# Cross-attention with feed-forward on one core: row maxima and constants in PSUM, a new order inside a step, an earlier feed-forward

## The diff under test

The row maxima of the scores are kept in PSUM from step 8 on, and so are the two constants by which `pss` and half of `kqe` are multiplied. The blocks of a step stand in a new order on all four engines. The feed-forward begins at step 66, not 68, and shares six steps with the attention; its up-projection and the transposed `h` exchange their PSUM banks, and some waits before its first products change with that.

```diff
-FFN_AT = NT + AT_O - AT_GU
+FFN_AT = NT + AT_X - AT_GU
...
+        c_psum = TPf[:, 16:16 + 2 * HG].rearrange("p (s h) -> p s h", s=2)
+        smax_ps = TPf[:, 0:2 * HG].rearrange("p (s h) -> p s h", s=2)
+        def smax_of(b, s):
+            return smax_sb[:, s, :] if isinstance(b, int) and b < 2 else smax_ps[:, s, :]
...
# loop of the last attention steps, all engines
-            for s in range(G):
-                step((FFN_AT + s) // G, (FFN_AT + s) % G)
-                ffn(0, s)
-            straight(ffn, G, 2 * G)
+            for s in range(2 * G):
+                if FFN_AT + s < NT + AT_E + 1:
+                    step((FFN_AT + s) // G, (FFN_AT + s) % G)
+                ffn(s // G, s % G)
...
# VectorE, step
-                    dve.tensor_scalar(pss[:, s, :], psm[:, s, :], 1.0 / P_SCALE, None, ALU.mult).then_inc(pss_ok, 1)
+                    if isinstance(b, int) and b < 2:
+                        dve.tensor_scalar(pss[:, s, :], psm[:, s, :], 1.0 / P_SCALE, None,
+                                          ALU.mult).then_inc(pss_ok, 1)
+                    else:
+                        dve.tensor_tensor(pss[:, s, :], psm[:, s, :], c_psum[:, 0, :], ALU.mult).then_inc(pss_ok, 1)
...
-                    dve.tensor_reduce(smax[:, s, :], heads(SB), axis=AX_X, op=ALU.max).then_inc(smax_ok, 1)
+                    dve.tensor_reduce(smax_of(b, s), heads(SB), axis=AX_X, op=ALU.max).then_inc(smax_ok, 1)
...
-                    dve.scalar_tensor_tensor(out=nbias[:, s, :], in0=smax[:, s, :], scalar=-1.0,
+                    dve.scalar_tensor_tensor(out=nbias[:, s, :], in0=smax_of(b, s), scalar=-1.0,
                                              in1=rkq[:, r, HG:2 * HG], op0=ALU.mult, op1=ALU.mult).then_inc(nb_ok, 1)
...
-                    dve.tensor_scalar(kqe[:, s, 0:HG], kss[:, s, :], epsk[:, 0:1], 2.0 ** -23,
-                                      ALU.add, ALU.mult).then_inc(kse_ok, 1)
+                        dve.scalar_tensor_tensor(out=kqe[:, s, 0:HG], in0=kss[:, s, :], scalar=epsk[:, 0:1],
+                                                 in1=c_psum[:, 1, :], op0=ALU.add, op1=ALU.mult).then_inc(kse_ok, 1)
+                if now(b, g) == 7:
+                    dve.memset(c_psum[:, 0, :], 1.0 / P_SCALE).then_inc(cst_ok, 1)
+                    dve.memset(c_psum[:, 1, :], 2.0 ** -23).then_inc(cst_ok, 1)
+                    dve.wait_ge(cst_ok, 2)
...
# feed-forward: up-projection and transposed h exchange banks (VectorE and ScalarE read accordingly)
-                    for banks, w in ((KQ, wgq), (SO, wuq)):
+                    for banks, w in ((KQ, wgq), (TM, wuq)):
...
-                        ins = te.transpose(TM[:, j * P:(j + 1) * P], hr[:, s, j * P:(j + 1) * P], ident_f[:, :])
+                        ins = te.transpose(SO[:, j * P:(j + 1) * P], hr[:, s, j * P:(j + 1) * P], ident_f[:, :])
...
# ScalarE, feed-forward, before the first Silu
+                    if now(b, g) == AT_GU:
+                        act.wait_ge(plo_ok, NT)
...
# TensorE, feed-forward, before the first gate product and the first transpose of h
-                    for s in (klo_ok, qlo_ok, exp_ok, olo_ok):
+                    for s in (klo_ok, qlo_ok, qse_ok, nb_ok):
                         te.wait_ge(s, NT)
                 if now(b, g) == AT_HT:
                     te.wait_ge(hlo_ok, B // 2)
-                    te.wait_ge(qse_ok, NT)
+                    for s in (exp_ok, olo_ok):
+                        te.wait_ge(s, NT)
```

More of the change, by code:

```diff
@@ L125, in build_program @@
         qshl = sb("qshl", [P, 2, 2, GW], F16)
-        smax = sb("smax", [P, 2, HG])
+        smax_sb = sb("smax", [P, 2, HG])
         nbias = sb("nbias", [P, 2, HG])
@@ L226, in build_program @@
         wmean = sb("wmean", [P, 3])
+        cst_ok = sem("cst_ok")
         winv = sb("winv", [P, F_CHUNKS])
@@ L471, in step @@
             def step(b, g):
+                if live(b, g, 0):
+                    s = g % 2
+                    need(pool, qsq_ok, b, g, 0)
+                    need(pool, ssq_ps, b, g, 0, 2)
+                    pool.tensor_tensor(qshl[:, s, 1, :], qsq[:, s, :], qshl[:, s, 0, :],
+                                       ALU.subtract).then_inc(qslo_ok, 1)
+                if now(b, g) == 2:
+                    roots(2, B // XB)
                 if live(b, g, AT_X):
@@ L477, in step @@
                                        ALU.mult).then_inc(pn_ok, 1)
[L478 to L489, removed]
+                if now(b, g) in range(1, 1 + B // XB):
+                    c_low(g - 1 if b == 0 else 3)
+                if now(b, g) == PREP_AT:
+                    ffn_roots(0)
                 if live(b, g, 0, NT + 1):
@@ L498, in step @@
                                        ALU.pow).then_inc(root_ok, 1)
[L499 to L504, removed]
+                if live(b, g, AT_X):
+                    s = (g - AT_X) % 2
+                    need(pool, phi_ok, b, g, AT_X)
+                    need_dma(pool, pT_in[s], b, g, AT_X, 2)
+                    pool.tensor_tensor(phl[:, s, 1, :], pn[:, s, :], phl[:, s, 0, :],
+                                       ALU.subtract).then_inc(plo_ok, 1)
             def ffn(b, g):
@@ L509, in ffn @@
                     pool.wait_ge(wc_ok, F_CHUNKS)
-                if now(b, g) == G:
+                if now(b, g) == G + 2:
                     ffn_roots(1)
@@ L568, in step @@
             def step(b, g):
+                split(now(b, g))
                 ln_high(now(b, g) - 1 if now(b, g) > 0 else None)
@@ L588, in step @@
                     copy_scaled(qhl[:, g, 0, :], QB, gcol[:, 0:1]).then_inc(qhi_ok, 1)
-                split(now(b, g))
                 if not isinstance(b, int) and g == 0:
@@ L595, in step @@
                                    scale=winv[:, bass.ds(b - 2, 1)], bias=roundc[:, 0:1]).then_inc(wr_ok, 1)
[L596 to L600, removed]
                 if live(b, g, 0):
@@ L609, in step @@
                     ins.then_inc(ksq_ok, 1)
-                A_out(now(b, g))
                 if now(b, g) in range(B // XB):
                     c_high(g)
+                if live(b, g, AT_O):
+                    s = (g - AT_O) % 2
+                    need(act, o_ps, b, g, AT_O)
+                    need(act, e_ps, b, g, AT_O, 2)
+                    act.activation(ohl[:, s, 0, :], OB, ACT.Copy, scale=O_SHIFT).then_inc(ohi_ok, 1)
+                A_out(now(b, g))
                 if now(b, g) in range(3, 7):
@@ L632, in ffn @@
                     need(act, f_y, b, g, AT_HT + 1, 2)
-                    act.activation(hqT[:, s, :, :], TM[:, :].rearrange("p (j n) -> p j n", j=FJ), ACT.Identity,
+                    act.activation(hqT[:, s, :, :], SO[:, :].rearrange("p (j n) -> p j n", j=FJ), ACT.Identity,
                                    bias=nroundc[:, 0:1]).then_inc(f_hT, 1)
@@ L773, in step @@
             def step(b, g):
+                if now(b, g) in (5, 6, 7):
+                    dve.wait_ge(ffn_in, 48)
+                    dve.tensor_reduce(absum[:, g - 1:g], stage[:, (g - 1) * 2048:g * 2048], axis=AX_X,
+                                      op=ALU.add, apply_absolute_value=True).then_inc(wsum_ok, 1)
+                ln_low(now(b, g) - 1 if now(b, g) > 0 else None)
                 if now(b, g) == 0:
                     layernorm(XB, 2 * XB)
+                if now(b, g) == PREP_AT:
+                    variances(ln_parts[0])
                 if live(b, g, AT_X):
@@ L785, in step @@
                                       ALU.add, ALU.mult).then_inc(qse_ok, 1)
[L786 to L792, removed]
                 if now(b, g) == 3:
@@ L799, in step @@
                                              in1=As[:, 0, hg, :], op0=ALU.mult, op1=ALU.subtract).then_inc(A_lo, 1)
[L800 to L807, removed]
-                    dve.tensor_reduce(smax[:, s, :], heads(SB), axis=AX_X, op=ALU.max).then_inc(smax_ok, 1)
[L809 to L819, removed]
-                    dve.scalar_tensor_tensor(out=nbias[:, s, :], in0=smax[:, s, :], scalar=-1.0,
-                                             in1=rkq[:, r, HG:2 * HG], op0=ALU.mult, op1=ALU.mult).then_inc(nb_ok, 1)
+                if live(b, g, AT_X):
+                    s = (g - AT_X) % 2
+                    need(dve, pss_ok, b, g, AT_X)
+                    dve.reciprocal(rinv[:, s, :], pss[:, s, :]).then_inc(rinv_ok, 1)
                 if not isinstance(b, int) and g == 2:
@@ L859, in step @@
-                if not isinstance(b, int) and g == 3:
-                    c = bass.ds((b - 2) * FW, FW)
-                    dve.wait_ge(wcl_ok, b - 1)
-                    dve.tensor_scalar(tern[:, c], stage[:, c], 1.0, None, ALU.min).then_inc(wc_ok, 1)
-                if (g - AT_E) % G == G - 1 and live(b, g, AT_E):
-                    bb = batch(b, g, AT_E)
-                    need(dve, e_ps, b, g, AT_E)
-                    dve.scalar_tensor_tensor(out=xs[:, bb, :], in0=EB[:, 0:DM], scalar=osc[:, 0:1],
```

(122 more changed lines are left out.)

## The program it belongs to

```python
x = x + attention(_layernorm(x), ctx)            # x (16, 128, 256), ctx (16, 128, 128), 16 heads of 128
x = x + feed_forward(_layernorm(x))
# attention
q, k, v = rmsnorm(x @ Wq, gq), rmsnorm(ctx @ Wk, gk), ctx @ Wv      # rmsnorm in each head
out = softmax(q @ k.T / sqrt(128)) @ v @ Wo
# feed-forward: activations rounded to 8 bits for each row, weights to -1, 0, 1
h = silu(bit_linear(x, w_gate)) * bit_linear(x, w_up)
return bit_linear(rms_norm(h, ln_weight), w_down)
```

## Where the time went without the edit

| | |
|---|---|
| median of three runs (lowest to highest) | 529.06 us (528.52 to 530.11) |
| profiled execution: its own time, its span | 530.74 us, 528.9 us |
| busy: VectorE (DVE), ScalarE (ACT), TensorE (PE), GpSimd (POOL) | 484.6 us 92%, 428.1 us 81%, 420.7 us 80%, 386.8 us 73% |
| chain that ended last | DVE 48%, issue 29%, POOL 11%, PE 5%, DMA 3%, ACT 3% |

### One profiled run, no edit

How to read it: one execution, slowest core, us unless ns; L and a number is a source line. 1 busy time by engine, 2 the same in 40 slices (tenths; PEclk the granted TensorE clock), 3 DMA queues, 4 the chain that set the end, 5 groups by cost and what they waited for, 6 DMA issues and landing times.

```text
span 528.9 us, 14416 instructions
## 1 busy us (share of the span) xinstructions
PE 420.7 (80%) x4456; PEld 316.9 (60%) x4456; DVE 484.6 (92%) x1303; ACT 428.1 (81%) x1447; POOL 386.8 (73%) x312
## 2 busy tenths in 40 slices
PE   0248275699999999999999999999999556678885
PEld 0137264577777777677776777777777343345554
DVE  1989969899999999999999999999999857899995
ACT  1079488498988989889898898988989638799983
POOL 1015628479989899998989999899989943666772
PEclk9999877799999999999999999999999999899999
DMA  7950713154734445354444535445464530000001
GB/s 278 347 170 22 233 46 81 41 81 85 155 79 100 99 91 108 79 114 85 99 99 84 114 79 111 87 95 104 89 114 85 117 60 2 1 20 32 30 30 51
DMA packets 145324, 50.16 MB, mean 95 GB/s; under 512 B 135952, under 2 KB 143120, under 8 KB 144784
## 3 DMA queue, kind: packets, MB, share of 16 engines
q1 hardware_dynamic: 144192, 46.68, 39.7%
q10 hardware_dynamic: 1104, 3.15, 1.7%
HBM read 14.16 MB, written 2.10 MB: 31 GB/s over the span
## 4 chain that ended last, share of the span: by engine, by line
DVE 48%; issue 29%; POOL 11%; PE 5%; DMA 3%; ACT 3%; DVEq 1%; POOLq 0%; ACTq 0%
DVE khl L855 9%; DVE khl L837 5%; DVE qhl L812 3%; POOL work L476 3%; DVE smax L808 3%; POOL qshl L482 3%; POOL rkq L497 3%; DVE ham L914 2%; DVE nbias L820 2%; DVE ohl L830 2%; DVE work L979 2%; DMA xs<-in_x 2%; DVE phl L843 2%; DVE kqe L848 1%; PE KQ L1128 1%
## 5 line engine op out<-in xcount | busy, mean ns | idle before, releaser
L576 ACT ACTIVATE work<-SO,nbias,rkq 128x128 f32<-128x128 f32 x256 | 115.1, 479 | 23.9 <-DVE nbias L820 23.8
L351 PE MATMUL KQ<-hT,wqs 128*128 (+1 forms) x1536 | 104.3, 226 | 19.3 <-DVE qhl L812 7.2
L497 POOL TENSOR_TENSOR rkq<-kqe,negh 128x8 f32<-128x8 f32 x65 | 108.6, 1670 | 13.6 <-DVE kqe L848 13.6
L351 PEld LDWEIGHTS KQ<-hT,wqs 128*128 128x128 f16 x1536 | 95.0, 101 | 28.5 <-DVE qhl L812 11.0
L488 POOL TENSOR_TENSOR phl<-work,phl 128x512 f16<-128x512 f32 x64 | 74.1, 1158 | 45.3 <-DVE phl L843 45.3
L351 PE MATMUL EB<-As,ohl 128*128 128x256 f16 x768 | 94.3, 273 | 0.0
L351 PEld LDWEIGHTS EB<-As,ohl 128*128 128x128 f16 x768 | 75.0, 98 | 21.5 <-issue 0.2
L476 POOL TENSOR_TENSOR work<-work,rinv 128x512 f32<-128x512 f32 x64 | 70.0, 1094 | 7.2 <-DVE rinv L789 7.2
L482 POOL TENSOR_TENSOR qshl<-work,qshl 128x512 f16<-128x512 f32 x64 | 75.2, 1174 | 0.1
L351 PE MATMUL SO<-pT,cs 128*128 128x512 f16 x192 | 53.0, 386 | 11.5 <-DMA pT<-phl 10.5
L351 PE MATMUL SO<-kT,qhl 128*128 128x128 f16 x768 | 54.7, 222 | 9.0 <-ACT work L576 6.6
(11 more groups left out here) (159 smaller groups left out, 945.0 us busy)
## 6 DMA issues: line engine op xcount, KB each, us to landing
xs<-in_x SPq DMA_DIRECT2D x4, 512.0 KB, 10.6
wvo<-in_wo SPq DMA_DIRECT2D x1, 2048.0 KB, 18.9
out<-wqs SPq DMA_DIRECT2D x16, 128.0 KB, 1.7
raw<-in_ctxT ACTq DMA_DIRECT2D x1, 1024.0 KB, 5.5
stage<-in_wk SPq DMA_DIRECT2D x1, 1024.0 KB, 13.4
stage<-in_wq SPq DMA_DIRECT2D x1, 1024.0 KB, 16.3
stage<-in_wq ACTq DMA_DIRECT2D x1, 1024.0 KB, 12.7
kT<-khl SPq DMA_TRANSPOSE x64, 2.9
```

The lines of the kernel that those rows point to most:

```text
L351: last = matmul(out, lhsT=left(i), rhs=right(j), start=start and n == 0, stop=stop and n == 2)
L497: pool.tensor_tensor(rkq[:, g % 4, :], kqe[:, g % 2, :], negh[:, 0:2 * HG], ALU.pow).then_inc(root_ok, 1)
L576: ins = act.activation(pe[:, s, c], SB[:, c], ACT.Exp, scale=rkq[:, (g - AT_X + 1) % 4, HG + h:HG + h + 1], bias=nbias[:, s, h:h + 1], acc ...
```

## A guess before measuring

VectorE was taken to set the pace from step 8 to 63 at 5.46 us a step, until TensorE binds at 5.18. 529 - 10 (loop) - 4.5 (tail) = 514.5 us, start zero; range 504 to 523.

## On the chip

Run time went down by 2.9%.

The changed kernel takes 513.86 us (513.16 to 516.28), beside 529.59 us of the kernel before: a ratio of 0.9706, with a 95% interval of 0.9661 to 0.9751. Its profiled execution spans 511.4 us; that of before spanned 528.9. So the two traces lie 17.5 us apart where the medians lie 15.7 apart.

What follows compares the result with a forecast made beforehand.

Steps and rivals of the forecast that it cites:

- the loop: Steps 8 to 63: VectorE could fall 0.6 us a step, 0.28 before TensorE binds; 0.18 taken for 56 steps, 10 us.
- the tail: From step 66 to the feed-forward's first VectorE instruction: both now begin together, 4.5 of 9.2 us counted as gain.
- the start: The reordered first eight steps: put at zero, give or take 3 us.
- The constants: Two constants in PSUM: guard two instructions that are seldom stretched, worth some tens of nanoseconds.
- The rival: Next query product waits behind `khl`, `nbias`; TensorE loop binds at 5.5 us, start loses 3 us: 532 us; slower 0.09.

## Review

### Why the prediction came out right, and where it did not

The total was forecast at 514.5 us and measured at 513.86. The sum took 10 us off for the loop, 4.5 for the tail and nothing for the start. The loop came out as forecast; the tail gave nothing and the start gave several microseconds. These two errors largely cancelled, so that the total came out so close is luck.

**The main cause.** Two changes to the order of work, and PSUM as the condition of one of them. The new order in the first eight steps brings step 8, marked by its reciprocal on VectorE, forward from 109.0 to 100.4 us; with the old order put back there alone, step 8 fell back to 109.1 and the time rose to 520.45 us. In steps 8 to 63 a step goes from 5.46 to 5.26 us, which makes 9.7 us (299.9 to 290.2), since two VectorE instructions, the cast of the probabilities and `nbias`, are no longer stretched by GpSimd. The two halves of the change bring it together. PSUM alone, added to the kernel before, brings these steps to 295.0 us. PSUM with the new order on every engine but GpSimd brings them to 294.2, which is no more than two traces differ by. GpSimd's new order takes off the last 4.0 us. Without PSUM the new order harms: a step took 6.03 us and the kernel 554.47 us.

**The loop, forecast at 10 us: right in mechanism and size.** The claim was that VectorE is busy throughout, that two of its instructions are stretched by GpSimd, that it could lose 0.6 us a step, and that 0.28 us of that is there before TensorE binds; two thirds of it, 0.18 us, were taken, which was a choice and not worked out. A step lost 0.20 us, the cast went from 785 to 427 ns and `nbias` from 463 to 151. Why the cast was stretched can be read from its starts between 120 and 400 us. In the kernel before 24 casts begin inside GpSimd's `qshl` subtraction and last 1.23 us on average, and 27 begin while GpSimd is idle and last 0.41 us. In the changed kernel none begins inside a subtraction; 11 begin 0.40 us or more into GpSimd's root and last 0.42 us. With GpSimd's old order put back the cast returned to 736 ns and the step to 5.36 us. The forecast had it that the trace of before shows a cast undisturbed beside the root; there, between 120 and 400 us, none ran beside it, so this link was a guess that the trace after bore out. The Trainium skill says that VectorE and GpSimd share SBUF interfaces, with contention where a VectorE instruction is "in a 2-port perf mode or with two SBUF inputs" (GPSIMD Engine Reference, section Specifications). The traces agree for `nbias`, which had two inputs in SBUF: 463 and 640 ns then, 151 with one of them in PSUM. In which mode the cast and `pss` run no trace shows.

**The constants, forecast as worth some tens of nanoseconds: wrong.** They were judged by the old order, where `pss` took 179 ns. In the new order `pss` stands where GpSimd does its subtractions, and without the constant in PSUM it took 787 ns. The step that failed is reading the price of a collision from the timing of before, while the same change moved the instructions against each other. The two halves were added up, but what one is worth depends on the other: PSUM, maxima and constants together, is worth 0.08 us a step in the old order and 0.78 in the new.

**The tail, forecast at 4.5 us: nothing came.** Beginning the feed-forward two steps earlier was to overlap two steps of work. It is worth 2.6 us: from step 63 to the first gated product of the feed-forward it takes 33.8 us, and 36.4 with the late start put back. But the new order makes the last attention steps slower, which the forecast did not count; the kernel before took 33.2 us with the late start. With GpSimd's old order and the early start it took 28.7 us, so GpSimd's order alone costs some 5 us there. A likely reason, not shown: these steps have little work, so what counts is the way of one item through the engines, on which the last subtraction of the probabilities now stands behind the root. Which of GpSimd's moves makes it so was not separated.

**The start, forecast at zero: 8.6 us at the mark of step 8, 6.6 in the medians.** The forecast gave the first eight steps zero, give or take 3 us, without a row read from them, though a fifth of the span lies there. They held a wait that the trace of before shows: VectorE idle for 3.95 us behind ScalarE, which waited 8.6 us for a scale that VectorE computed late in step 3.

**The rival, 532 us by a longer loop through TensorE: it did not bind.** It had the next query product wait for the low part of q. Between 120 and 400 us of the changed kernel TensorE's weight loads waited 0.2 us for that. What does stand in the way is a transfer. SyncE's queue holds the transposition of k behind that of the probabilities, whose last part GpSimd now delivers at the end of its step. TensorE's products waited 13.1 us for k in those 280 us and its weight loads 11.2; in the kernel before its weight loads waited 1.1. With the two transfers exchanged the wait of the products fell to 0.7 us and the kernel took 505.20 us.

### What to carry to other kernels

A collision between two engines is a matter of which instructions meet, so it moves when either engine's order moves: price it in the new order, and ask of every small instruction what will be running beside it. When an order changes, follow each result to its last consumer, queues of transfers included; the cheapest gain here, 8.7 us in the medians and 5.2 in the traces, was one exchange in such a queue. And where a change touches start, loop and end, account for them separately by marks in the trace: a right total can hold two wrong terms.

### What the runs showed of the hardware

- Operations of 512 values in a row on GpSimd hold up some VectorE instructions until they end: an instruction of 4 values in a row, `nbias` with both inputs in SBUF, took 0.15 us undisturbed and up to 1.0 us begun inside such an operation. GpSimd's root of 8 values in a row, 1.64 us long, does not: 11 casts begun 0.40 to 0.50 us into it lasted 0.41 to 0.42 us. So the length of GpSimd's instruction alone does not tell whether it disturbs.
- Not every VectorE instruction is touched. In the kernel with `pss` at 787 ns the reciprocal of `pss`, with one SBUF input, took 157 to 178 ns in each of its 64 executions, 45 of which began inside GpSimd's `qshl` subtraction. The Trainium skill has that a VectorE instruction with at most one SBUF input, outside the 2-port modes, does not contend with GpSimd (SBUF — State Buffer, section Who interferes with whom); these rows agree.
